# Spare expert tiles that name tokens of their own, and a scatter flag less

### What does this kernel compute?

```python
x = x + attention(layernorm(x), ctx, ctx, lengths)      # x: (32, 128, 512)
x = x + ffn(layernorm(x))

def ffn(hidden):                                        # E = 8 experts, K = 2
    x = hidden.reshape(-1, D)
    shared = silu(x @ shared_gate_w) * (x @ shared_up_w) @ shared_down_w
    top_val, top_idx = top_k(x @ router_w, K)
    probs = zeros_like(logits).at[arange(T)[:, None], top_idx].set(sigmoid(top_val))
    xin = probs.T[:, :, None] * x[None]
    gate, up = split(einsum('etd,edf->etf', xin, gate_up_w), 2, axis=-1)
    expert_out = einsum('eti,eid->etd', silu(gate) * up, down_w)
    return shared + expert_out.sum(axis=0)
```

### What does the change do?

GpSimd makes one more iota ahead of the spare rows, so that list row k of the eight spare ones names tokens 128 k to 128 k + 127; before, each of them named tokens 0 to 127. The waits on the semaphore of the constants are counted up by one. On VectorE the step that sets the flag where the owner is 8 is gone.

```diff
-        sp.wait_ge(consts, 12)
+        sp.wait_ge(consts, 13)
         sp.dma_start(list_dram[2 * P:LIST_ROWS], spare.rearrange("p k c -> p (k c)")).then_inc(blank_written, 16)
...
         pool.wait_ge(consts, 10)
+        G.iota(blank_i[0:E, :], pattern=[[1, P]], base=0, channel_multiplier=P).then_inc(consts, 1)
         G.tensor_copy(spare, blank[0:LIST_ROWS - 2 * P, :, :]).then_inc(consts, 1)
-        pool.wait_ge(consts, 11)
+        pool.wait_ge(consts, 12)
         G.tensor_copy(spare[:, :, 0], blank_i[0:LIST_ROWS - 2 * P, :]).then_inc(consts, 1)
...
             then(V.tensor_reduce(last, ends[:, 1], AX.X, ALU.max))
             then(V.scalar_tensor_tensor(last, nth, 0.0, last, ALU.is_equal, ALU.max))
-            then(V.scalar_tensor_tensor(last, owner, float(E), last, ALU.is_equal, ALU.max))
             then(V.tensor_copy(row_u[:, 0:1], line))
```

More of the change, by code:

```diff
@@ L1140, in constants @@
         G.tensor_copy(num_e[:, 0], iota_i[:, 0:E]).then_inc(consts, 1)
-        pool.wait_ge(consts, 15)
+        pool.wait_ge(consts, 16)
         G.iota(iota_i[:, 0:1], pattern=[[1, 1]], base=0, channel_multiplier=1).then_inc(consts, 1)
-        pool.wait_ge(consts, 16)
+        pool.wait_ge(consts, 17)
         G.tensor_copy(num_p[:, :], iota_i[:, 0:1]).then_inc(consts, 1)
         G.tensor_scalar(region[:, 0], num_e[:, 0], float(T), None, ALU.mult).then_inc(consts, 1)
-        pool.wait_ge(consts, 18)
+        pool.wait_ge(consts, 19)
         G.iota(iota_i[:, :], pattern=[[P, B], [0, TOP]], base=0, channel_multiplier=1).then_inc(consts, 1)
@@ L1153, in constants @@
                             ALU.add).then_inc(consts, 1)
-        pool.wait_ge(consts, 23)
+        pool.wait_ge(consts, 24)
         G.tensor_copy(entry[:, :, :, 0], iota_i[:, :].rearrange("p (t k) -> p t k", k=TOP))\
@@ L1389, in choose @@
             if g == 0:
-                dve.wait_ge(consts, 30)
+                dve.wait_ge(consts, 31)
             then(V.tensor_copy(which[:, p], top_idx[:, tiles, 0:TOP]))
@@ L1786, in rank @@
             p = g % 2
-            pe.wait_ge(consts, 30)
+            pe.wait_ge(consts, 31)
             pe.wait_ge(choices_done, g + 1)
```

### What does the profiler show before the change?

How to read it: one execution, slowest core, us unless ns; L and a number is a source line. 1 busy time by engine, 2 the same in 40 slices (tenths; PEclk the granted TensorE clock), 3 DMA queues, 4 the chain that set the end, 5 groups by cost and what they waited for, 6 DMA issues and landing times.

```text
span 1315.5 us, 27002 instructions
## 1 busy us (share of the span) xinstructions
PE 1185.5 (90%) x9153; PEld 495.4 (38%) x9153; DVE 896.1 (68%) x1412; ACT 916.3 (70%) x1361; POOL 846.5 (64%) x1109
## 2 busy tenths in 40 slices
PE   2888899899999989999999776989999999999994
PEld 0222222222222322232232354645455555555552
DVE  6887899799989989999999364656643333333331
ACT  1686798799989878888888743657245556555562
POOL 6355576876699898999972366467425555555552
PEclk9998999899999989999999867999999999999997
DMA  4387764455555555565643651331136666666673
GB/s 132 93 246 244 210 182 137 138 167 169 154 161 157 164 151 165 162 181 148 189 137 107 191 200 49 96 82 52 62 97 113 126 114 113 124 111 107 123 124 45
DMA packets 129356, 181.72 MB, mean 138 GB/s; under 512 B 29950, under 2 KB 63742, under 8 KB 129224
## 3 DMA queue, kind: packets, MB, share of 16 engines
q1 hardware_dynamic: 110632, 142.26, 36.8%
q0 software_dynamic: 18592, 37.73, 16.2%
HBM read 109.15 MB, written 70.24 MB: 136 GB/s over the span
## 4 chain that ended last, share of the span: by engine, by line
PE 43%; DMA 20%; issue 10%; POOL 10%; ACT 7%; DVE 5%; SPq 4%; POOLq 1%; ACTq 0%; DVEq 0%
PE o_ps L758 16%; DMA out_dram<-f_x,ids_all 16%; PE score_ps L739 8%; PE score_ps L720 8%; PE f_gu_ps L1759 4%; ACT probs L636 3%; PE f_down_ps L1779 2%; DVE neg_max L567 2%; ACT o_sb L643 2%; POOL f_x_first L1288 2%; DMA stack<-nm_rows 1%; PE f_plan_ps L1747 1%; SPq L262 1%; POOL list_dram L1235 1%; PE turn_ps L697 1%
## 5 line engine op out<-in xcount | busy, mean ns | idle before, releaser
L567 DVE TENSOR_REDUCE neg_max<-score_ps 128x2 f32<-128x1024 f32 x512 | 606.8, 1213 | 67.2 <-PE score_ps L720 62.7
L636 ACT ACTIVATE probs<-score_ps 128x1024 f32<-128x1024 f32 x512 | 521.9, 1023 | 97.9 <-PE score_ps L739 90.9
L758 PE MATMUL o_ps<-probs,v_t 128*32 128x256 f32 x4096 | 334.1, 398 | 18.3 <-ACT o_sb L643 16.6
L720 PE MATMUL score_ps<-stack 48*128 48x512 f16 x1024 | 206.2, 399 | 42.0 <-DMA stack<-split_dram 26.7
L739 PE MATMUL score_ps<-stack 50*128 50x512 f16 x1024 | 203.6, 394 | 6.8 <-DMA stack<-nm_rows 5.1
L1307 POOL DMA_INDIRECT out_dram<-f_x,ids_all x71 | 112.3, 1582 | 142.4 <-DMA out_dram<-f_x,ids_all 63.2
L1838 PE MATMUL f_gu_ps<-gate_up,f_xt 128*128 x852 | 195.5, 379 | 0.0
L758 PEld LDWEIGHTS o_ps<-probs,v_t 128*32 128x32 f32 x4096 | 83.0, 108 | 160.9 <-issue 153.1
L1376 DVE TENSOR_TENSOR f_hid_t<-f_ht_ps,f_hid_t 128x256 f16<-128x256 f32 x103 | 43.7, 424 | 127.0 <-ACT f_hid_t L1617 127.0
L739 PEld LDWEIGHTS score_ps<-stack 50*128 50x128 f16 x1024 | 49.2, 93 | 206.9 <-issue 108.8
L1516 DVE SCALAR_TENSOR_TENSOR f_hid<-f_gu_ps,up_scale_all,f_gate 128x256 f32<-128x256 f32 x71 | 34.4, 484 | 121.4 <-ACT f_gate L1657 121.4
(11 more groups left out here) (248 smaller groups left out, 1610.7 us busy)
## 6 DMA issues: line engine op xcount, KB each, us to landing
stack<-split_dram SPq DMA_DIRECT2D x384, 64.0 KB, 2.3
split_dram<-split_sb SPq DMA_DIRECT2D x64, 256.0 KB, 3.5
o_dram<-o_sb SPq DMA_DIRECT2D x128, 128.0 KB, 4.0
x_in<-in_x_dram SPq DMA_DIRECT2D x32, 256.0 KB, 3.7
ctx_sb<-in_ctx_dram SPq DMA_DIRECT2D x32, 256.0 KB, 4.0
gate_up<-in_L_ffn_gate_up_w_dram SPq DMA_DIRECT2D x8, 1024.0 KB, 6.5
num<-o_dram SPq DMA_DIRECT2D x32, 256.0 KB
x_again<-in_x_dram SPq DMA_DIRECT2D x32, 256.0 KB
```

Of the source, the lines that this page charges most:

```text
L567: nc.vector.tensor_reduce(neg_max[:, t % 2, pair // 2, :, column_of:column_of + 1], score_ps[:, (2 * n) % SCORE_RING], AX.X, ALU.max, nega ...
L636: nc.scalar.activation(probs[:, n % PROBS_RING], score_ps[:, slot], ACT.Exp, scale=1.0 / SCORE_SCALE)\
L720: last = nc.tensor.matmul(score_ps[:, (2 * n) % SCORE_RING, half], stack[rows, t % 2, 0, pair, g * P:(g + 1) * P], stack[rows, t % 2, 1, p ...
L758: last = nc.tensor.matmul(o_ps[row:row + SLOT, cols], v_t[:, t % 2, g, 2 * pair + half, :], probs[:, n % PROBS_RING, half, q * L // 2:(q + ...
```

### What were the times without the change?

| | value |
|---|---|
| three runs, median (lowest, highest) | 1318.4 us (1317.33, 1322.51) |
| the profiled execution, its own time | 1317.23 us |
| its span | 1315.5 us |
| TensorE busy (share of the span) | 1185.5 us (90%) |
| GpSimd (POOL) busy | 846.5 us (64%) |
| scatters `out_dram<-f_x,ids_all` on the chain that ended last | 16% of the span |
| first and last start of a scatter | 983.4 us, 1305.4 us |
| TensorE busy in 1220 to 1270 us | 49.91 of 50 us |
| TensorE busy in 1270 to 1316 us | 25.94 of 46 us |

### What was expected?

Serial scatters, not TensorE, were taken to set the end. The last scatter starting 7.7 us earlier, less 0.7 us for shared DMA engines, gave 7 us (0.53%): 1311.2 us predicted, 8 times in 10 between 1308.5 and 1315.

### Did it help?

Faster: a run takes 0.56% less time than it did.

The changed kernel takes 1311.49 us (median of 6 runs, 1310.46 to 1315.11), the kernel before, in runs beside them, 1318.84 us (6 runs, 1317.33 to 1322.51). The ratio is 0.9944, with a 95% interval of 0.9927 to 0.996. That is 7.35 us or 0.56%: faster, clear of zero, and the interval reaches over both sides of the half per cent.

A forecast was written before the change was run, and what follows sets the result against it.

The forecast's parts named there:

- the half per cent: Whole kernel: gain of 0.53% lies right at 0.5%; chances faster by over 0.5% 0.58, within 0.39, slower by over 0.03.
- Scatters, not TensorE, set the end: Expert stage: TensorE paces first, a y every 4.5 us; at the end serial scatters, 4.6 to 5.9 us each, are slower.
- Which tiles are spare: Tiles 0 to 70: 65 waited for y alone, 66 for a DMA, so 66 ends the last expert; 67 to 70 spare.
- The new start of the last scatter: End of expert stage: tile 70's scatter starts near 1297.7 us instead of 1305.44, 7.7 us earlier; 66 and 67 stay.
- The 0.27 us from y to start: Scatters of tiles 68 and 69: each starts about 0.27 us after its y is there, at 1291.6 and 1295.7 us.
- Sharing the DMA engines: Last landing: two issues only 1.9 us apart share the DMA engines, put at 0.7 us, within the spread of landings.
- What follows the last landing: End of the kernel, after the last scatter has landed: claimed to stay as it was.
- The new row numbers and the VectorE step: Iota at the start and dropped VectorE step: each a few tenths of a us at most, with opposite signs.
- The route to a slower time: Overlap and GpSimd's shifted start delay others: last three landings twice as long, 3 us more at the start, giving 1326 us.

### Why was the prediction right, though every start came late?

The main cause of the gain is that the scatters of tiles 68, 69 and 70, the last of the spare ones, no longer wait for the one before to land. The flag of a tile is what makes them wait so. The last scatter used to start at 1305.44 us, 8.2 us after its data (the tile's product y) was there, and now starts at 1298.35 us, 0.4 us after. With the new token rows kept and only the flag of the spare tiles put back, the kernel took 1318.44 us against 1317.93 us of the kernel before (ratio 1.0007, interval 0.999 to 1.0024): the gain is that of the flag, and at most 0.1% can be that of the rows.

1. **Scatters, not TensorE, set the end.** The forecast took the last stretch by itself, not the 90% that TensorE is busy. In 985 to 1280 us TensorE is busy for 294 of 295 us in both kernels, so no flag costs anything there that lasts. Behind it the tail of the kernel before is 18.3 us from the last tile's y to the end, of which 8.2 us was waiting in turn. This held.
2. **Which tiles are spare.** From what released two scatters it was argued that tile 66 closes the last expert and 67 to 70 are spare. It held: when the flag was cleared wherever a tile belongs to no expert, 67 no longer waited for the landing before it and 66 still did. In the changed kernel 66 and 67 wait for a landing and 68 to 70 don't. With the flag put back on 68 or on 70 alone, just that scatter of the last three waits again for the one right before it.
3. **The new start of the last scatter.** Forecast were 1291.6, 1295.7 and 1297.7 us for the last three, measured 1292.38, 1296.49 and 1298.35 us, each 0.65 to 0.8 us late. Their y's were all 0.75 us late. The forecast also had the starts of 66 and 67 stay, and they moved from 1283.58 and 1289.21 to 1284.51 and 1290.03 us. This step failed. Nothing shows that the change did it: single executions reach the last tile's y at times up to 5.4 us apart, in this pair GpSimd is already 0.64 us late at 9 us, with the first changed instruction at 127 us, and with all of the change but the missing flags the kernel took the time of the one before. The 0.27 us from y to start held for 68 and 69. Counted from tile 70's y the gain is 8.2 - 0.4 = 7.8 us, forecast 7.7.
4. **Sharing the DMA engines.** The forecast took 0.7 us off for two scatters 1.9 us apart, a size that it worked out from no row. From issue to landing the last scatter took 4.9 us before and 5.3 us after, and from its start to the end of the program 10.06 and 10.35 us: 0.3 to 0.4 us more in this pair. Over all traces, the two kernels with that distance took 10.35 and 10.29 us from the last start to the end, and the four in which the last scatter waits for a landing 9.46 to 10.06 us, in the mean 9.77: 0.55 us more, between 0.2 and 0.9. So 0.7 us is of the right size, and the runs don't fix it further. What follows the last landing stayed, as forecast, at 5.1 to 5.2 us before and 5.0 to 5.1 after.
5. **The new row numbers and the VectorE step.** The forecast said a few tenths with opposite signs. The iota (the GpSimd instruction that writes the row numbers) takes 0.225 us, and the plan became 0.19 us shorter without the VectorE step. Neither can be seen in the time.
6. **The route to a slower time** was a set of landings twice as long. The last three took 4.7, 5.0 and 5.3 us, against 4.6, 4.6 and 4.9 us before. It didn't come. Its price of 1326 us doesn't follow from its own terms either: 3 us more at the start and one last landing longer by 4.7 us give about 1319 us, and three such landings in a row about 1328 us.

Sum: 7.8 us by the last start, less 0.3 us by what follows it, less 0.75 us by which the data came later in the profiled execution: 6.8 us in the spans (1315.5 to 1308.7). The medians of six runs each differ by 7.35 us (1318.84 to 1311.49), forecast 7. Counted from the last tile's y to the end, the single traces give 18.3 - 10.7 = 7.6 us against the kernel before and 17.6 - 10.7 = 6.9 us against the one with the flags put back. That 1311.2 us lies only 0.3 us from 1311.49 us is in part luck: the six runs of the changed kernel spread over 4.65 us, the interval of the ratio is about 4.4 us wide, and the forecast's own sum, 1318.4 - 7, makes 1311.4 us. On which side of the half per cent the result fell was left open by the forecast, and the interval leaves it open too.

Why the flags were needed at all, and how one row of numbers does away with them: when all spare tiles add to tokens 0 to 127, two in flight would be two additions to the same rows. The Trainium skill, "DMA: Bandwidth & Descriptors", section "Two DMAs through the same engine are not ordered", says that the order an author can count on is that of the completion semaphore. No run here measured what two additions to the same rows in flight do, so this case doesn't show it; the flag is that semaphore wait, and rows of their own take away the need for it.

How much a serial scatter costs is seen from its parts. The wait that ends with the landing costs 4.6 to 4.8 us, and then about 0.8 us (0.77 to 0.81) pass until the next start. Of the 5.4 us of a period bytes move in three slices of 0.9 us. For tile 67 of the kernel before, the start is 1289.21, the first bytes fall between 1290.8 and 1291.7 us, the last between 1292.6 and 1293.5 us, and the landing is at 1293.94 us. So most of the empty time lies ahead of the bytes, in the 1.57 us that GpSimd is busy with the issue and the 0.8 us before it. The Trainium skill, "DMA: Bandwidth & Descriptors", section "Anatomy of one DMA — SWDGE (gpsimd) path", puts most of a fixed cost of about 2 us into the confirmation of the last write, and its formula would give an estimate of 2.0 + 0.6 = 2.6 us for 256 KB. Here 0.4 to 1.3 us pass from the last bytes to the landing, and the whole takes 4.6 to 4.8 us; for this adding scatter the measurement decides. What filled the gap in these runs was overlap; a quicker issue was not tried.

The flags don't cost alike. Against tile 70's y, the flag on the last tile alone moved the last start by 3.5 us, that on tile 68 alone by 2.5 us (one execution each), and clearing that of tile 67 too moved it by nothing, since the tiles behind it wait for their own data. All of 68 to 70 together cost 7.5 to 7.8 us by the last start; the flag on 69 alone was not run. The sum can be followed in the kernel before: the scatter of 67 starts 2.4 us after its y (1289.21 against 1286.82 us), the y's of 68, 69 and 70 come 4.5, 4.1 and 1.75 us apart, and the serial starts 5.5, 5.4 and 5.4 us apart, which adds 1.0, 1.2 and 3.6 us: 8.2 us in all. Nothing behind the last tile can take it back.

### What carries over to other kernels?

When padding work is forced into a serial order because it all aims at the same rows, give it rows of its own, if it adds nothing there, and drop the order; look for this above all at the end of a kernel, where a wait isn't caught up. Price a serial step as the landing plus the turnaround of the issuing engine, here 4.7 + 0.8 us, set against the pace at which the data come. And for a change in the tail compare traces from the last common event (here the last tile's y): that event itself lay between 1295.7 and 1301.2 us in six executions, one of each kernel.

### What did the runs show that was not expected?

Two adding scatters issued 1.9 us apart, with 0.3 us between the end of one issue and the start of the next, hinder each other little: from its start to the end of the program the last took 10.3 us in both kernels that had this order, against 9.5 to 10.1 us in the four where it waited for a landing. And adding to the same 128 output rows scatter after scatter, one at a time, is no slower than adding to fresh ones: 4.59 and 4.58 us to land against 4.65 and 4.67 us.
